# Routing and gather of the first quarter made as jobs of attention's last three periods

### What does this kernel compute?

```python
x = x + tanh(g_xattn[0]) * xattn(layernorm(x), ctx, mask, ...)      # 16 heads of 16
# the feed-forward part, on layernorm(x):
logits = einsum('bsd,ed->bse', x, gate_w)
affinity = transpose(softmax(logits, axis=-1), (0, 2, 1))
gating, idx = top_k(affinity, k)                                    # k = S // E * 2 = 32
x_in = x[bidx, idx]                                                 # the gather
h = silu(einsum('bekd,eid->beki', x_in, w_gate)) * einsum('bekd,eid->beki', x_in, w_up)
x_e = einsum('beki,edi->bekd', h, w_down)
out = zeros_like(x).at[bidx, idx].add(gating[..., None] * x_e)
# result: x + tanh(g_ffn[0]) * out
```

### What does the change do?

The routing and gather of quarter 0 (26 pieces: two transposes for the ranks, and for each of four groups four products, one transpose of the one-hot matrix and one gating product) become jobs of attention, at slots of its last period with units (r = G) and of the two after it. The class `Gather` holds their tiles and semaphores in the room that lasts over both parts; the pieces for quarters 1 to 3 stay where they were and use the same methods. The odd groups of quarter 0 use second tiles, laid over attention's `xnT`, `qx` and `kx`. The scaling of the second layer norm of the last two groups goes from POOL to DVE. The expert part begins with its weight loads and the load of x.

```diff
+class Gather:
+        self.onehotT = [keep.sb("onehotT", [P, QB, DC, S], BF16), None]
...
+    def of(self, name, g):
+        return self.odd[name] if g < QG and g % 2 else {"xg": self.xg, "xhi": self.xhi, "xlo": self.xlo, "gx": self.gx}[name]
+    def last_user(self, g):
+        return g - 2 if g < QG else g - 1
...
+    def split_lo(self, pool, g):
+        pool.wait_ge(self.gxhi_ready, g + 1)
+        for b in range(GB):
+            self.nc.gpsimd.tensor_tensor(self.of("xlo", g)[:, b], self.of("xg", g)[:, b], self.of("xhi", g)[:, b],
+                                         ALU.subtract).then_inc(self.gxlo_ready, 1)
...
+    def one_hot(self, dve, g):
+        dve.wait_ge(*self.end_of("rank_out", g // QG))
+        if g:
+            dve.wait_ge(self.beside_full, self.full("x", g - 1, 1, 1))
+            dve.wait_ge(self.hotb_ready, g)
...
 # attention: the order of the jobs
+        AT = ((G, 0), (G, 8),
+              (G, 10), (G + 1, 0), (G + 1, 1), (G + 1, 2), (G + 1, 3), (G + 1, 4),
+              (G + 1, 6), (G + 1, 8), (G + 1, 10), (G + 1, 10), (G + 1, 11), (G + 1, 13),
+              (G + 2, 0), (G + 2, 1), (G + 2, 2), (G + 2, 3), (G + 2, 4), (G + 2, 6),
+              (G + 2, 7), (G + 2, 8), (G + 2, 9), (G + 2, 10), (G + 2, 12), (G + 2, 14))
+        pieces = {(kind, g, n * 2 + ch): (kind, g, n, ch) for kind, g, n, ch in k_.beside[-1]}
+        jobs = sorted(jobs + [at + what for at, what in zip(AT, pieces)], key=lambda job: job[:2])
 # attention, sync
+                if (r, s) == (G, 1):
+                    sp.wait_ge(xln_stored, 16 * QG)
+                    sp.wait_ge(q_full, G * 2)
+                    for g in range(2):
+                        k_.load_group(sp, g)
+                if (r, s) in ((G + 1, 0), (G + 1, 8)):
+                    k_.load_group(sp, 2 if s == 0 else 3)
+                if (r, s) in ((G + 1, 3), (G + 1, 12), (G + 2, 4), (G + 2, 11)):
+                    k_.store_group(sp, ...)
 # attention, gpsimd
-                if s == 1 and 0 <= r - 3 < G:
+                if s == 1 and 0 <= r - 3 < G - 2:
...
+                if s == 1 and G - 2 <= r - 3 < G:
+                    one_over(1, r - 3, stats2_ready, rstd2_link)
+                if (r, s) in ((G, 6), (G, 13), (G + 1, 6), (G + 1, 13)):
+                    k_.split_lo(pool, (r - G) * 2 + (s > 6))
 # attention, scalar
+                if (r, s) in ((G, 4), (G, 12), (G + 1, 4), (G + 1, 11)):
...
+                    k_.split_hi(act, g)
+                if (r, s) in ((G, 11), (G + 1, 5), (G + 1, 13), (G + 2, 7)):
+                    k_.hot_b(act, ...)
 # attention, vector
+                if r == G and 2 <= s <= 2 + K // 8:
+                    k_.rank_piece(chain, 0, s - 2)
+                if (r, s) in ((G, 9), (G + 1, 3), (G + 1, 11), (G + 2, 4)):
+                    k_.one_hot(dve, ...)
+                if (r, s) == (G + 1, 1):
+                    k_.affinity_parts(dve, parts, 0)
+                if s == 2 and G - 2 <= r - 3 < G:
+                    g = r - 3
+                    dve.wait_ge(rstd2_link, g * 2 + 2)
+                    dve.wait_ge(xln_stored, g * 16)
+                    dve.wait_ge(xlnT_full, g * 2)
+                    for b in range(GB):
+                        nc.vector.tensor_scalar(xln[:, b, :], x2[:, b, :], mv[:, 1, b, 0:1], rstd[:, 1, b:b + 1],
+                                                ALU.subtract, ALU.mult).then_inc(xln_ready, 1)
 # experts, sync
-            load_group(0)
-            for z in range(STAGES):
+            for z in range(3):
                 load_weights(z)
-            for g in range(QG):
-                load_group(g + 1)
-                store_group(g)
-                if g < 2:
-                    load_weights(STAGES + g)
             load_x(0)
+            for z in range(3, 6):
+                load_weights(z)
+            k_.load_group(sp, QG)
 # experts, tensor
-            for what in beside[-1]:
-                aside(*what)
 # experts, scalar
-            for what in beside[-1]:
...
-                read(*what)
-                if kind == "gate":
-                    for z in ((0, 1), (2,), (3, 4), (5,))[g]:
-                        weight_hi(z)
+            for z in range(3):
+                weight_hi(z)
             x_hi(0)
+            for z in range(3, 6):
+                weight_hi(z)
```

More of the change, by code:

```diff
@@ L46 @@
 NT = SLOTS // 512
+NQ = 4
+QB = B // NQ
+QG = QB // GB
+ST = E * FC
+HALF = FC // 2
+RING = 3
+STAGES = 4
+CB = 2
+QC = QB // CB
 class Chain:
@@ L139, in constants, with __init__, end_of, full @@
     return c
+class Gather:
+    RANKED, PARTED = 1 + 2 * (K // 8) + 3, 3
+    def __init__(self, nc, keep, c, xln_dram, rows_in):
+        self.nc, self.c = nc, c
+        self.xln_v = xln_dram.rearrange("(g b) p d -> g p b d", b=GB)
+        self.rows_in = rows_in
+        self.work = keep.sb("work", [P, S], F32)
+        self.top = keep.sb("top", [P, 8], F32)
+        self.sel = keep.sb("sel", [P, S], F32)
+        self.ones = keep.sb("ones", [P, S], F32)
+        self.rank = keep.sb("rank", [P, S], F32)
+        self.pos = keep.sb("pos", [P, QB * E], F32)
+        self.aff3 = keep.sb("aff3", [P, QB, 3, E], BF16)
+        self.rest = keep.sb("rest", [P, QB, E], F32)
+        self.xg = keep.sb("xg", [P, GB, D], F32)
+        self.xhi = keep.sb("xhi", [P, GB, D], F32R)
+        self.xlo = keep.sb("xlo", [P, GB, D], F32R)
+        self.hot = keep.sb("hot", [P, GB, E, K], F32R)
+        self.hotb = keep.sb("hotb", [P, GB, E, K], BF16)
+        self.gx = keep.sb("gx", [P, E, DC, GB, K], F32)
+        self.gsel = keep.sb("gsel", [P, GB * DC, 3 * E], F32)
+        self.onehotT = [keep.sb("onehotT", [P, QB, DC, S], BF16), None]
+        self.odd = {}
+        self.beside_full = keep.sem("beside_full")
+        self.beside_out = [keep.sem("beside_out0"), keep.sem("beside_out1")]
+        self.rank_link, self.rank_ready, self.aff3_link, self.aff3_ready = (
+            keep.sem(n) for n in ("rank_link", "rank_ready", "aff3_link", "aff3_ready"))
+        self.xg_loaded = [keep.sem("xg_loaded0"), keep.sem("xg_loaded1")]
+        self.gx_stored = [keep.sem("gx_stored0"), keep.sem("gx_stored1")]
+        self.gxhi_ready, self.gxlo_ready, self.hot_ready, self.hotb_ready = (
+            keep.sem(n) for n in ("gxhi_ready", "gxlo_ready", "hot_ready", "hotb_ready"))
+        self.gating_ready = keep.sem("gating_ready")
+        steps = NQ * ST
+        self.beside = {t: [] for t in range(-1, steps + 1)}
+        for q in range(NQ):
+            at = [-1] * 26 if q == 0 else [(q - 1) * ST + (2 * i + 4 if i else 0) for i in range(26)]
+            self.beside[at[0]].append(("rank_in", q, 0, 0))
+            self.beside[at[1]].append(("rank_out", q, 0, 0))
+            for gi in range(QG):
+                g = q * QG + gi
+                for i, (n, ch) in enumerate(((0, 0), (0, 1), (1, 0), (1, 1))):
+                    self.beside[at[2 + gi * 6 + i]].append(("x", g, n, ch))
+                self.beside[at[6 + gi * 6]].append(("hotT", g, 0, 0))
+                self.beside[at[7 + gi * 6]].append(("gate", g, 0, 0))
+        for n in range(NQ * QC):
+            q, i = n // QC, n % QC
+            self.beside[(q + 1) * ST + 7 + 4 * i if q < NQ - 1 else steps].append(("sum", n, 0, 0))
+        self.number, self.when = {}, {}
+        for t in range(-1, steps + 1):
+            for what in self.beside[t]:
+                self.number[what], self.when[what] = len(self.number), t
+    def end_of(self, kind, g, n=0, ch=0):
+        m = self.number[kind, g, n, ch]
+        return self.beside_out[m % 2], m // 2 + 1
+    def full(self, kind, g, n=0, ch=0):
+        return self.number[kind, g, n, ch] + 1
+    def of(self, name, g):
+        return self.odd[name] if g < QG and g % 2 else {"xg": self.xg, "xhi": self.xhi, "xlo": self.xlo, "gx": self.gx}[name]
+    def last_user(self, g):
+        return g - 2 if g < QG else g - 1
+    def stored(self, g):
+        return self.gx_stored[g % 2], 16 * (g // 2 + 1)
+    def load_group(self, sp, g):
+        if self.last_user(g) >= 0:
+            sp.wait_ge(self.gxlo_ready, (self.last_user(g) + 1) * GB)
+        sp.dma_start(self.of("xg", g)[:], self.xln_v[g]).then_inc(self.xg_loaded[g % 2], 16)
+    def store_group(self, sp, g):
+        for ch in range(DC):
+            sp.wait_ge(*self.end_of("x", g, 1, ch))
+        sp.dma_start(self.rows_in[g], self.of("gx", g)[:].rearrange("p e c b k -> p (e c b k)")).then_inc(self.gx_stored[g % 2], 16)
+    def product(self, pe, kind, g, n, ch, bank):
+        nc, c = self.nc, self.c
+        if kind == "rank_in":
+            end = nc.tensor.transpose(bank[:, 0:P], c["aff"][:, g * P:(g + 1) * P], c["id32"][:])
+        if kind == "rank_out":
+            pe.wait_ge(self.rank_ready, g + 1)
+            end = nc.tensor.transpose(bank[:, 0:P], self.rank[:], c["id32"][:])
+        if kind == "x":
+            pe.wait_ge(self.hot_ready, g + 1)
+            pe.wait_ge(self.gxlo_ready, (g + 1) * GB)
```

(149 more changed lines are left out.)

172 lines of the change are left out of this document (36 added, 136 removed).

### Where does the old version spend its time?

One profiled execution on the slowest core, in us unless ns is written; L12 is line 12 of the kernel. 1 busy time (PEld: TensorE's weight loads), 2 busy tenths in 40 slices (PEclk: granted clock), 3 DMA queues, 4 the chain that ended last, 5 costly groups with the idle time before them and its releaser, 6 DMA issues.

```text
span 1914.2 us, 36504 instructions
## 1 busy us (share of the span) xinstructions
PE 1758.4 (92%) x11912; PEld 1504.6 (79%) x11912; DVE 1469.0 (77%) x4543; ACT 1051.9 (55%) x2232; POOL 631.2 (33%) x773
## 2 busy tenths in 40 slices
PE   4899999999998746999999999999999999999994
PEld 2677777777777635888888888888888888888883
DVE  1899999999999645777767877767877766777654
ACT  1888888888988533444443444443544433443323
POOL 6467666766675323012112212111221110120101
PEclk8999999999999757999999999999999999999996
DMA  7887988898887144344354465354465354463405
GB/s 210 229 231 223 252 261 233 230 250 260 233 238 201 53 164 154 124 148 169 122 166 165 155 208 194 122 176 160 159 215 183 110 176 149 151 211 128 145 21 192
DMA packets 237291, 343.32 MB, mean 179 GB/s; under 512 B 16816, under 2 KB 181808, under 8 KB 235056
## 3 DMA queue, kind: packets, MB, share of 16 engines
q1 hardware_dynamic: 237104, 340.99, 57.2%
HBM read 231.88 MB, written 109.05 MB: 178 GB/s over the span
## 4 chain that ended last, share of the span: by engine, by line
PE 60%; DMA 1%; POOL 1%; SPq 1%; ACT 1%; issue 0%; DVE 0%; DVEq 0%; ACTq 0%
PE e_y L984 6%; PE e_y L983 6%; PE e_y L982 6%; PE e_g L965 6%; PE e_g L966 6%; PE e_g L967 6%; PE e_u L965 6%; PE e_u L967 6%; PE e_u L966 6%; PE e_beside L1002 2%; PE e_beside L1024 2%; POOL e_xlo L1157 1%; SPq L905 0%; DMA y<-e_cy 0%; PE e_beside L1009 0%
## 5 line engine op out<-in xcount | busy, mean ns | idle before, releaser
L1130 ACT ACTIVATE e_hh<-e_g 128x512 f32<-128x512 f32 x256 | 153.1, 598 | 532.7 <-PE e_g L967 532.6
L1307 DVE TENSOR_TENSOR e_hh<-e_u,e_hh 128x512 f32<-128x512 f32 x256 | 176.7, 690 | 285.9 <-PE e_u L967 285.1
L535 ACT ACTIVATE a_prob<-a_negs,a_negmax 128x128 f32<-128x128 f32 x1024 | 327.0, 395 | 66.2 <-DVE a_negmax L613 64.9
L1151 POOL TENSOR_TENSOR e_xr<-e_xf,e_xr 128x256 fp32r<-128x256 f32 x128 | 110.9, 898 | 642.7 <-ACT e_xr L1053 642.7
L983 PE MATMUL e_y<-e_wlo,e_hhi 128*128 128x256 f32 x1024 | 289.7, 283 | 0.0
L984 PE MATMUL e_y<-e_whi,e_hlo 128*128 128x256 f32 x1024 | 289.5, 283 | 0.0
L982 PE MATMUL e_y<-e_whi,e_hhi 128*128 128x256 f32 x1024 | 288.5, 282 | 0.6 <-DVE e_hlo L1313 0.6
L1221 DVE TENSOR_TENSOR e_wlo<-e_stage,e_whi 128x1024 fp32r<-128x1024 f32 x192 | 244.0, 1272 | 4.8 <-ACT e_whi L1047 4.8
L613 DVE CUSTOM_DVE_ANT_0 a_negs<-a_score,a_far 128x128 f32<-128x128 f32 x1024 | 234.3, 285 | 0.0
L1047 ACT ACTIVATE e_whi<-e_stage 128x1024 fp32r<-128x1024 f32 x192 | 202.0, 1053 | 39.6 <-DMA e_stage<-wu 39.6
L965 PE MATMUL e_g<-e_xr,e_whi 128*128 128x512 f32 x512 | 204.8, 400 | 11.0 <-POOL e_xr L1151 11.0
(11 more groups left out here) (139 smaller groups left out, 3608.5 us busy)
## 6 DMA issues: line engine op xcount, KB each, us to landing
e_stage<-wg SPq DMA_DIRECT2D x64, 512.0 KB, 6.1
e_stage<-wu SPq DMA_DIRECT2D x64, 512.0 KB, 5.4
e_stage<-wd SPq DMA_DIRECT2D x64, 512.0 KB, 5.2
k_scratch<-a_kx SPq DMA_DIRECT2D x96, 256.0 KB, 5.0
q_scratch<-a_qx SPq DMA_DIRECT2D x96, 256.0 KB, 3.1
a_qs<-q_scratch SPq DMA_DIRECT2D x64, 384.0 KB, 5.5
a_kb<-k_scratch SPq DMA_DIRECT2D x128, 192.0 KB, 5.5
rows_in<-e_gx SPq DMA_DIRECT2D x16, 1024.0 KB, 4.4
```

What stands on the lines that cost most here:

```text
L535: end = nc.scalar.activation(prob[:, u % 4, h, :], negs[:, u % 2, h, :], ACT.Exp, scale=-1.0, bias=negmax[:, u % 2, h:h + 1])
L1307: nc.vector.tensor_tensor(hh[:, t % 2, :], u_ps[t % 2][:], hh[:, t % 2, :], ALU.mult).then_inc(hh_ready, 1)
```

### How long did it take before?

| | |
|---|---|
| time, median of 3 runs | 1915.35 us (1913.26 to 1915.53) |
| the profiled execution | 1915.97 us, span 1914.2 us |
| TensorE busy | 1758.4 us, 92% |
| VectorE (DVE) busy | 1469.0 us, 77% |
| ScalarE (ACT) busy | 1051.9 us, 55% |
| GpSimd (POOL) busy | 631.2 us, 33% |
| chain that ended last | TensorE 60% of the span; POOL split of the gathered x parts (L1157) 1% |

### What happened to the run time?

The kernel now needs 1.7% less time.

The kernel after took 1883.09 us (median of 4 runs, 1879.4 to 1887.01), the kernel before 1915.04 us (4 runs): ratio 0.9833 with a 95% interval of 0.9816 to 0.985, or 32 us less. The span of the profiled execution fell from 1914.2 to 1882.7 us. TensorE's busy time hardly moved (1757.1 us for 1758.4), nor did DVE's (1469.7 for 1469.0), so no work was saved; only waiting went. In the kernel before, the dip in the page's row of TensorE (8, 7, 4, 6) is slices 13 to 16, which is 574 to 766 us.

A forecast was written before the change was run, and what follows sets the result against it. Where the change acts, the prediction took nothing but latency to bound the kernel. Its terms, -49 + 7 + 10 = -32 us, gave 1883 us, 8 in 10 between 1871 and 1898.

The forecast's parts named there:

- three terms: Gather stretch before the experts -49 us, attention's last full period +7 us, attention's tail +10 us net: sum -32 us.
- The stretch from the end of routing in attention to the first expert product: Between attention and experts, 62.7 us through four single-buffered gathers; taking gathers and routing out removes 49 us.
- What stays of it: Before the first expert product: three weight loads, the x load, its copy and POOL split, estimated at 14 us.
- The last full period: Attention's period at 598 to 640 us, DVE busy 40.0 of 42 us: ranking, one-hot and copies add 7 us.
- The tail: Attention's end, engines idle nearly half the time or more: gathers cost 17 us, less 7 us for normalisations: net 10 us.
- The second price: In attention's tail: the last two normalisations going from POOL (4.8 us of scaling each) to DVE save 7 us.
- TensorE's in-order jobs: In the tail, the last group's transposes stand behind two groups of gather products; part of the 17 us price.
- the single one-hot tile: In the tail, the gather products' one-hot tile has one buffer; part of the 17 us price.
- The rival: Tail overlaps nothing, gathers' serial hops hold up attention jobs: 50 us come back, about 1921 us; slower given 0.03.

### Why was the prediction right?

The predicted time was 1883 us, the measured one 1883.1 us. Its three terms held one by one, measured between the same five points in both traces. The stretch from the end of routing in attention to the first expert product was to lose 49 us and lost 48.5 (63.6 to 15.1 us). What stays of it was estimated at 14 us and took 15.1, with other parts: the transfers until x has landed took 9.1 us in place of 12, at 278 GB/s over the stretch in place of 176, and POOL's split of x took 4.75 us in place of 2.8. The last full period, in which DVE was busy 32.5 of 34.3 us, was to gain 7 us and gained 7.7. The tail was to gain 10 us net and gained 9.4 (8.1 and 1.3). The expert part did not move (1170.4 and 1171.0 us).

**The main cause.** The gathers of the first quarter no longer stand between attention and the experts: 48.5 us removed there, 17 us given back in attention. That sum is one thing; where the gain comes from is another. With the same pieces put behind attention, so that only their first loads, one copy and one transpose ran beside its last steps, the kernel took 1890.6 us, 24 us less than before. So most of the gain does not need the overlap. The stretch of gathers alone fell from 63.6 to 47.1 us. Of that, 8.0 us came from the groups alternating between two sets of tiles: with one set it was 55.1 us and the kernel took 1899.7 us. The other 8.4 us are a net figure: 10.9 us saved in the gathers themselves, where the weight copies and a one-hot copy left ScalarE's program between one group's products and the next group's split (a cycle of one group took 12.0 and 12.9 us, then 8.9 and 8.7 us); 2.8 us saved at the start, as the first load was done before attention ended; and 5.3 us lost at the end, where the weights are now loaded and split beside x. This division is read from traces; no run moved the weight work alone. The faster scaling gives that kernel another 5.7 us in attention's tail. Overlap is worth the last 9.2 us by the stages, 7.5 us by the median times: it takes 32.0 us more out of the stretch and gives 22.8 us of them back. These shares hold for the parts added in this order; in another order the scaling, for one, is worth nothing that the runs show.

**DVE in the last full period.** The prediction said that added DVE work costs its full length there. With eight more pairs of ranking instructions (4.9 us more DVE busy time) this period grew by 6.6 us, from 42.0 to 48.5 us. That it costs at least its full length is shown. Why it costs more stays open: TensorE's granted clock fell from 0.80 to 0.65 at the same time, and the change itself added 5.6 us of DVE work and 7.7 us of time while the clock fell from 0.90 to 0.80.

**The tail: right in sum, wrong in its parts.** The prediction priced the gathers in the tail at 17 us, for which it gave reasons but no sum, and took off 7 us for moving two scalings of the layer norm from POOL to DVE. The second price was read from the kernel before, where nothing else fills that path; there the move alone does bring it (1906.9 for 1914.4 us, 5.8 us in the stages). In the kernel after, the same move brings nothing that the times show: with the scaling back on POOL it took 1879.9 us, not 1890, because the transposes that need the result stand in TensorE's program behind the last group's gather products and waited only 0.4 us for POOL. So the gathers cost the tail 9.4 us as it is built now, 6.6 us with the scaling on POOL (42.5 for 35.9 us), and 15.1 us only against a tail that already has the faster scaling. Taken in the order scaling first, gathers second, the two terms are near what was forecast (5.8 and 15.1 us); as a gain within the finished kernel, the 7 us of the scaling are wrong. The weak step is adding a gain read from the old chain to a stretch that the change itself fills. That the net still came out at 9.4 us owes something to luck: against the old tail the gathers cost 6.6 us and not 17, and the missing 7 us made up for most of it.

**What the tail's price is.** The prediction named TensorE's in-order jobs and the single one-hot tile. ScalarE's order, which it did not name, was a good part of it: two gather instructions that waited for a load (1.7 us) and for a product (2.4 us) stood ahead of attention's own copies, and moving them one slot later shortened the first part of the tail from 27.3 to 23.0 us, about 1.1 us of which may be the clock. (That kernel took 1879.9 us, within the scatter of the kernel after.) The price of the one-hot tile by itself was not tried.

**The other side.** The rival had every gather keep its serial hops in the tail and hold up a job each, 50 us back there. (Its 1921 us should by its own terms be about 1923: 1915 less 49, plus 50 and 7.) Attention gave back 17 us in all. TensorE was busy 33.8 of the tail's 45.3 us, for 20.2 of 35.9 before (two stages each): 13.7 us more work in 9.4 us more time, so its idle time fell by only 4.2 us. And 50 us were not there to come back: the gathers as they are now built, put behind attention, took 32.0 us more in their stretch than the kernel after, and of these 22.8 us did come back.

### What carries over to other kernels?

Before moving serial work under other work, see what makes it long where it stands: second buffers, foreign instructions taken out of the program between its steps and an earlier first load gave half of this gain with hardly any overlap. Price an overlap by the stage that receives it: where DVE was busy 95% of a period, all that was added to it came out as time, and even the tail, whose engines waited for hops, did not take the work for nothing. Of the 32.0 us that the overlap took away, 22.8 us came back. A saving read from a chain holds only while that chain sets the end: when two parts of a change meet on one stretch, one part can make the other worthless, which a run with one of them undone shows.

### What did the runs show of the hardware that was not expected?

POOL's split of x (four subtractions of 128x256) took 2.78 us in the kernel before and 4.75 us in the kernel after. The operation is the same; in the kernel after, DVE subtracts weights at the same time, as its timeline shows:

```profile
705.37 1.23 DVE L1357 TENSOR_TENSOR e_wlo<-e_stage,e_whi 128x1024 fp32r<-128x1024 f32 x1 [0.21 <-ACT e_whi L1251]
708.03 2.90 DVE L1357 TENSOR_TENSOR e_wlo<-e_stage,e_whi 128x1024 fp32r<-128x1024 f32 x2 [1.44 <-ACT e_whi L1251]
```

Two of DVE's subtractions take 2.90 us there where one alone takes 1.23 us, so both engines lose. The split stands on the path, and this difference is 2 us of the 15.1 us of that stretch. The Trainium skill, page "SBUF — State Buffer", section "SBUF: two separate sides", has DVE and GpSimd share a pair of ports under an exclusive lock, which a DVE operation with two SBUF inputs takes against a GpSimd operation that reads SBUF. The trace agrees: 4.75 for 2.78 us; no run here took DVE's part away in that place.

TensorE's granted clock rose where the gathers filled the tail, from 0.64 and 0.59 to 0.83 and 0.78 of full speed in its two parts, that is, more of it at 2.4 GHz and less at 1.2 GHz. In the last period with units it fell instead, from 0.90 to 0.80 with the gathers' work and to 0.65 with eight more pairs of ranking on DVE, while TensorE was busy 28.8 of 34.3, 33.0 of 42.0 and 36.9 of 48.5 us. One output projection took 1.99 us at the full clock and 3.12 us at 0.61. What the clock alone is worth to the kernel was not tried.
